# Thirty-two identity products taken out of TensorE's order ahead of the FFN

## What was changed

All calls of `warm_up`, its definition, its constant and its semaphore go. The products of zeros, all other products, and their order stay; the other engines' programs are the same.

```diff
-WARM = 24
...
-            def warm_up(i):
-
-                if i == WARM:
-                    pe.wait_ge(lora_added, 1)
-                pe.matmul((pL[2] if i < WARM else pL[0])[:, 0, 0:P], ident[:], ident[:], start=True, stop=True).then_inc(warm_mm, 1)
...
                 if b0 is not None:
                     context(b0)
-                if s == 1:
-                    warm_up(15)
-                    warm_up(16)
                 if s == 2:
                     soma_rows(4)
-                if s == 0:
-                    warm_up(5)
...
                 if s == 0:
-                    warm_up(7)
                     small_rows(1)
                 if s == 2:
                     language_products(0)
                     language_products(1)
-                    warm_up(28)
...
                 if s == 0:
-                    warm_up(9)
-                    warm_up(10)
                     lora_products(0)
...
-                if s == 2:
-                    warm_up(31)
                 if b3 is not None:
                     down(b3, 4)
                 if s == 2:
                     hidden_rows(4)
-                if s == 1:
-                    warm_up(18)
-                    warm_up(19)
                 if b0 is not None:
                     mods(b0, 1)
...
             hidden_rows(0)
             centre_wout()
-            warm_up(0)
             soma_rows(0)
-            warm_up(1)
-            warm_up(2)
-            warm_up(3)
             turn_blend()
             hidden_rows(1)
             small_rows(0)
-            warm_up(4)
             for s in range(13):
                 body(s)
```

More of the change, by code:

```diff
@@ L227, in build @@
             "bmax_done", "halfb_done", "n2_done", "gd_done", "alpha_done", "alpha_rows_done", "centre_done", "blend_done"))
-        warm_mm, ld_x1, ld_rows = sem("warm_mm"), sem("ld_x1"), sem("ld_rows")
+        ld_x1, ld_rows = sem("ld_x1"), sem("ld_rows")
         cold_done, heat_mm, late_mm = sem("cold_done"), sem("heat_mm"), sem("late_mm")
@@ L1064, in body @@
                     up(b3, 6)
-                if s == 2:
-                    warm_up(27)
                 if b3 is not None:
@@ L1080, in body @@
                     language_products(1)
-                    warm_up(28)
                 if b3 is not None:
                     down(b3, 0)
-                if s == 0:
-                    warm_up(8)
                 if s == 11:
@@ L1089, in body @@
                     small_rows(2)
-                if s == 2:
-                    warm_up(29)
                 if s == 0:
-                    warm_up(9)
-                    warm_up(10)
                     lora_products(0)
-                if s == 1:
-                    warm_up(17)
                 if s == 11:
@@ L1101, in body @@
                     language_products(2)
-                    warm_up(30)
                 if b3 is not None:
@@ L1119, in body @@
                     hidden_rows(4)
-                if s == 1:
-                    warm_up(18)
-                    warm_up(19)
                 if b0 is not None:
                     mods(b0, 1)
-                if s == 1:
-                    warm_up(20)
                 if b3 is not None:
@@ L1129, in body @@
                 if s == 1:
-                    warm_up(21)
                     lora_products(2)
-                    warm_up(22)
                 if b1 is not None:
@@ L1144, in body @@
                 if s == 0:
-                    warm_up(11)
                     soma_rows(1)
@@ L1151, in body @@
                 if s == 1:
-                    warm_up(23)
                     lora_products(3)
@@ L1175, in body @@
                     warm_late(1)
-                if s == 0:
-                    warm_up(12)
                 if s == 1:
                     soma_rows(3)
-                if s == 0:
-                    warm_up(13)
                 if s == 10:
@@ L1185, in body @@
                     warm_late(12)
-                if s == 0:
-                    warm_up(14)
                 if s == 10:
@@ L1194, in body @@
                     warm_late(5)
-                if s == 1:
-                    warm_up(24)
                 if b2 is not None:
```

## The program it belongs to

```python
# layer 0: gates, 8 leaky scans over time per feature, a gated output, a norm
ctx = causal_ema(x, tau_ctx)
wg = sigmoid(concat([x, ctx]) @ Wg.T + bg);  gated = x * wg
h1 = gelu(x @ Wn1.T + bn1)                       # 32 wide
mod = 0.5 + sigmoid(h1 @ Wn2.T + bn2)            # 8 wide
traces = [causal_ema(gated * mod[..., d], tau_raws[d]) for d in range(8)]
temporal = sum_d(traces[d] * softmax(blend, axis=0)[d])
gate = sigmoid(temporal @ Wtemp.T + btemp)
soma = gelu(x @ Wsoma.T + bsoma)
x = x + layernorm((soma * gate) @ Wout.T) * gamma + beta
# layer 1: a shared and a chosen expert FFN (512 wide), mixed by a small gate
x = x + w0 * expert_ffn(x, type_label) + w1 * shared_ffn(x)
# layer 2: a LoRA product and an embedding, both chosen by language
x = x + (x @ A[lang].T) @ B[lang].T + emb[lang]
# layer 3: pooling with masked softmax weights; the scores come from tanh(x @ W1 + b1) @ v
x = x + (softmax(mask(scores)) @ x) / cnt
```

## Baseline

| | before |
|---|---|
| three runs, us | 159.88, 160.42, 160.7 |
| profiled execution, us (its span) | 160.78 (159.0) |
| PE busy | 151.6 us, 95% |
| PEld busy | 136.8 us, 86% |
| DVE busy | 125.7 us, 79% |
| ACT busy | 100.3 us, 63% |
| POOL busy | 98.7 us, 62% |
| granted clock of TensorE, mean | 1.00 |
| share of the chain that ended last, PE | 90% |
| share of that chain, L784 | 4% |

### Its profile

How to read it: one execution, slowest core, us unless ns; L and a number is a source line. 1 busy time by engine, 2 the same in 40 slices (tenths; PEclk the granted TensorE clock), 3 DMA queues, 4 the chain that set the end, 5 groups by cost and what they waited for, 6 DMA issues and landing times.

```text
span 159.0 us, 3360 instructions
## 1 busy us (share of the span) xinstructions
PE 151.6 (95%) x1026; PEld 136.8 (86%) x1026; DVE 125.7 (79%) x278; ACT 100.3 (63%) x243; POOL 98.7 (62%) x118
## 2 busy tenths in 40 slices
PE   7899999998999999999999999999999999999963
PEld 5668778795998999989999999989999999997852
DVE  0677999887999999999999999799974583473662
ACT  3689552669764552548784877578587867754550
POOL 6018985898999889776669876677677425300000
PEclk9999999999999999999999999999999999999999
DMA  4999300000120440251061116201711721311122
GB/s 118 266 360 315 131 4 4 0 0 6 14 117 0 145 160 0 70 175 66 6 196 43 66 37 186 102 20 48 228 68 41 224 77 33 110 70 33 42 99 68
DMA packets 10339, 14.91 MB, mean 94 GB/s; under 512 B 2114, under 2 KB 6082, under 8 KB 10322
## 3 DMA queue, kind: packets, MB, share of 16 engines
q1 hardware_dynamic: 10146, 14.50, 29.2%
q10 hardware_dynamic: 176, 0.20, 0.4%
HBM read 10.23 MB, written 1.05 MB: 71 GB/s over the span
## 4 chain that ended last, share of the span: by engine, by line
PE 90%; DVE 4%; issue 3%; ACT 1%; DVEq 0%; ACTq 0%
PE pAcc L849 17%; PE pL L831 9%; PE pL L832 9%; PE pL L833 9%; PE pPool L1019 5%; PE pL L784 4%; PE pHead L927 3%; PE pAcc L867 3%; PE pAtt L980 3%; PE pTail L946 2%; PE pL L1038 2%; PE pAtt L901 2%; PE pL L799 2%; PE pPool L1002 2%; PE pL L798 2%
## 5 line engine op out<-in xcount | busy, mean ns | idle before, releaser
L1400 DVE TENSOR_TENSOR_SCAN trace<-alpha_t,pHead 128x512 f32<-128x512 f32 x24 | 29.2, 1217 | 0.4
L1426 DVE TENSOR_TENSOR hid<-gact,pL 128x512 f32<-128x512 f32 x32 | 21.3, 670 | 7.0 <-ACT gact L597 6.1
L597 ACT ACTIVATE gact<-pL 128x512 f32<-128x512 f32 x32 | 19.1, 597 | 10.1 <-PE pL L833 9.8
L392 POOL TENSOR_TENSOR ewi_lo<-ew,ewi_hi 128x512 fp32r<-128x512 f32 x16 | 20.5, 1284 | 5.2 <-ACT ewi_hi L606 5.2
L404 POOL TENSOR_TENSOR mix<-mix,trace 128x512 f32<-128x512 f32 x16 | 20.4, 1278 | 0.6 <-DVE trace L1400 0.6
L831 PE MATMUL pL<-x1hi,swi_hi 128*128 128x256 f32 x64 | 20.7, 323 | 0.0
L831 PE MATMUL pL<-x1hi,ewi_hi 128*128 128x256 f32 x64 | 19.4, 304 | 0.0
L1389 DVE TENSOR_TENSOR pHead<-pHead,gated 128x512 f32<-128x512 f32 x24 | 16.6, 691 | 3.1 <-PE pHead L927 2.7
L832 PE MATMUL pL<-x1lo,ewi_hi 128*128 128x256 f32 x64 | 18.0, 282 | 0.0
L833 PE MATMUL pL<-x1hi,ewi_lo 128*128 128x256 f32 x64 | 18.0, 282 | 0.0
L832 PE MATMUL pL<-x1lo,swi_hi 128*128 128x256 f32 x64 | 18.0, 281 | 0.0
(11 more groups left out here) (167 smaller groups left out, 415.1 us busy)
## 6 DMA issues: line engine op xcount, KB each, us to landing
ew<-in_experts SPq DMA_DIRECT2D x8, 512.0 KB, 3.6
ewo<-in_experts SPq DMA_DIRECT2D x8, 256.0 KB, 2.6
mask<-masktab SPq DMA_DIRECT2D x8, 256.0 KB, 2.3
lang<-langtab SPq DMA_DIRECT2D x8, 160.0 KB, 3.0
out<-res SPq DMA_DIRECT2D x8, 128.0 KB, 1.8
xT<-in_xT SPq DMA_DIRECT2D x1, 512.0 KB, 6.8
swi<-in_swi SPq DMA_DIRECT2D x1, 512.0 KB, 7.7
xT<-in_xT SPq DMA_DIRECT2D x1, 384.0 KB, 6.0
```

The costliest lines, as they stand in the source:

```text
L392: pool.tensor_tensor(lo, w, hi.bitcast(F32), ALU.subtract).then_inc(ew_lo, 1)
L597: act.activation(gact[:, j % 2], bank(n, 2 * j)[:, :], ACT.Gelu_apprx_tanh).then_inc(gelu_done, 1)
L1400: dve.tensor_tensor_scan(trace[:, two].rearrange(flat), alpha_t[:, two].rearrange(flat), mod_ps(n, r).rearrange(flat), 0.0, ALU.mult, ALU. ...
L1426: dve.tensor_tensor(hid[:, 2 * j:2 * j + 2], gact[:, j % 2], bank(n, 2 * j + 1)[:, :], ALU.mult).then_inc(hid_done, 1)
```

## Expected

Between 12 and 36.5 us VectorE was taken to set the pace, with TensorE and VectorE both full behind 40 us. Gains of 0.9 + 0.4 + 1.3 = 2.6 us gave 160.4 - 2.6 = 157.8 us, range 156.4 to 159.5.

## Measured

Run time went down by 0.67%.

The changed kernel takes 159.65 us, the median of 13 executions (158.55 to 161.03), against 160.78 us (159.88 to 163.42) for 13 of the kernel before: ratio 0.9933, 95% interval 0.9908 to 0.9958. That is 1.1 us faster where 2.6 were forecast. The profiled execution took 158.75 us, 2.0 less than the 160.78 of before, so it isn't a typical one.

A forecast was written before the change was run, and what follows sets the result against it.

The forecast's parts named there:

- the clock would hold: Before 36.5 us: TensorE staying at its 1.2 GHz level was held unlikely, as the stretch stays over 80% busy.
- the lead would be carried to the end whole: Behind 40 us: TensorE and VectorE are both full, nothing changes, and the 2.6 us reach the end.
- the way to a slower kernel: New gaps put TensorE back at 1.2 GHz: about 173 us; chance of slower by over 0.5% 0.09.
- The price that the prediction gave: At 1.2 GHz, some 19 us of products before 36.5 us take 38; the FFN starts about 13 us later.
- The gain of VectorE's waits: Before the FFN: only VectorE's waits for products behind identities come back, 0.9 + 0.4 + 1.3 = 2.6 us.
- First stage: pPool product of batch 0, 0.96 us late: 0.9 us gained, then bound by ScalarE's spread copies ending at 13.9 us.
- Second stage: Two VectorE waits of 0.20 and 0.23 us, both behind identities: 0.4 us gained.
- Third stage: Seven identities, 1.55 us, stand ahead of the product that VectorE waits 1.28 us for: 1.3 us gained.
- The reading behind the price of the clock: First hidden-row pair took 1.19 us against 0.43 for a later pair, so TensorE starts at its 1.2 GHz level.

The follow-up runs named there:

- stage 0's identities alone: Against the kernel before, only the eight identity products between 11 and 19 us stay, the other 24 are out: 162.37 us, ratio 0.9979.

## Looking back

### Why the prediction was wrong

The forecast was 157.8 us, 2.6 us faster, with 156.4 to 159.5 as range. The kernel came to 159.65 us against 160.78, 1.1 us faster and just above the range. The direction and the mechanism of the gain were right, and two steps failed: that the clock would hold, and that the lead would be carried to the end whole. In the traces used here the granted clock of TensorE is either 1.00, its 2.4 GHz level, or 0.50, its 1.2 GHz level.

**Main cause of the shortfall: TensorE's clock falls to its 1.2 GHz level in most executions.** The prediction named this as the way to a slower kernel and held it unlikely, because TensorE would stay over 80% busy. It did stay so (4.39 to 4.86 us of each five from 15 to 30 us in a trace of the changed kernel), and the clock fell all the same. Of 13 executions of the changed kernel only four kept a mean granted clock of 0.999 or more, and their median is 158.9 us. Eight were at 0.978 or 0.979, with a median of 160.75 us, no faster than the kernel before, which kept at least 0.996 in all of 58 executions. The median of all 13, 159.65 us, lies between the two groups. So of the 1.5 us that it falls short of the forecast, the clock takes about 0.8 (159.65 - 158.9); between the medians of the two groups it is about 1.9. In a trace of a kernel that is the same up to 39 us (a GpSimd subtraction behind that is shortened) the clock was 0.50 from 16.1 to 22.9 us, a pair of 256-column float32 instructions took 1.06 us instead of about 0.6, VectorE waited 1.94 us for the gate made from them, and its first product of batch 2 in the bank pPool, the last one that it had waited for before the change, came 1.49 us later than at full clock. The price that the prediction gave, 13 us for 19 us of real products, was far off too: the clock came back after 6.8 us, and part of the slowdown went into the idle time that the identities had left.

That the missing identities cause it is shown by the kernel before, where it never came; that it isn't one place of them alone was tried by leaving some in. With the first seven of 32 alone in (up to 11 us), 10 of 12 executions were at 0.979 or less. With eight from 11 to 19 us in, 11 of 12 were at 0.989 or less, in its trace the clock fell at 8.9 and at 29.4 us, and the median was 162.37 us. With ten from 19 to 30 us in, 9 of 12 were at 0.989 or less. With 13 put into TensorE's idle gaps, 7 of 12. No set of those tried holds the clock; all 32 do.

The Trainium skill, in "TensorE: Matmul & The Clock Gate", section "What's actually happening", says that the throttled level is the default and that activity releases it, and its table of states ties the lower level to an idle array. The trace agrees on two levels only, 0.50 and 1.00 with mixtures where a microsecond holds a step. It shows no idle time that would go with the fall: in the two microseconds before the one at 16.1 us TensorE's record is busy for 0.96 and 1.00 us, and its timeline marks no idle time from 10.9 us up to the fall. The ends of products in that record are modelled, so it doesn't show how full the array was. What the measurement decides is that busy time in the profile isn't enough to argue that the clock holds.

**The gain of VectorE's waits: 2.6 us forecast, 2.33 found.** Two traces start with transfers that land at different times, so places are counted from a mark that both share, ScalarE's rounding of the weights `swi` behind their transfer (11.30 us before, 10.84 after). Counted so, in two executions at full clock, VectorE is ahead by 2.33 us at its first pPool product of batch 2, the last place where it had waited (36.77 us before, 33.98 after).
- First stage, 0.9 forecast, 0.65 found. ScalarE's six copies of the spreading weights, which this product needs, were named as the bound. They end at 13.45 us after the change, the product starts at 13.50, and VectorE begins at 14.05 with 0.36 us of wait left; the 0.6 us from the copies to VectorE were left out of the sum.
- Second stage, 0.4 forecast, 0.93 - 0.65 = 0.28 found. Both waits went, 0.20 and 0.23 us, but two VectorE scans of the context in this part got longer, one from 1.60 to 1.75 us and one from 1.22 to 1.51.
- Third stage, 1.3 forecast, 2.33 - 0.93 = 1.40 found: the wait of 1.28 us is 0.22, and one of 0.22 us ahead of it is gone. This step was right.

**"The lead is carried to the end" failed.** The prediction held that nothing behind 40 us changes, as TensorE and VectorE are full there. The lead grows to 2.80 us, and falls to 1.71 at the normalisation of batch 1 (44.58 us before, 42.41 after), where VectorE has a new wait of 1.01 us for `rstd`, the factor of the normalisation, that GpSimd makes; at the end of the span 1.54 are left. The prediction left out GpSimd, which was already busy for 9.76 us of the ten from 40 to 50 us in the kernel before. With one GpSimd subtraction of 1.28 us cut to 8 of 512 columns in the changed kernel, the wait is gone and the lead doesn't shrink there (1.32 us before it, 1.30 behind it, in an execution with a clock fall). The same cut in the kernel before gives nothing (ratio 0.9995, 0.9970 to 1.0021).

**In sum:** 2.6 us forecast, 2.33 gained ahead of the FFN, about 1.5 left at the end behind GpSimd (by the medians at full clock 160.78 - 158.9 = 1.9), and in 8 of 13 executions, by their median, the clock takes it all. The median gains 1.1.

**The reading behind the price of the clock.** That TensorE starts at 1.2 GHz was read from a first pair of hidden-row products of 1.19 us against 0.43 for a context pair. The two are products of different lines; the later hidden-row pair of the same size held the chain of waits for 0.68 us. At a granted 0.50 such a pair took 1.17 us in another trace, which speaks for the reading. But the first pair took 0.67 us in the traces of three other kernels, so it doesn't hold for every execution.

Open: what exactly in TensorE's work lets the clock fall, and whether fewer than 32 identities, spread over all of 6 to 36 us, would hold it. More than 13 spread over the whole part weren't tried, nor the last seven (30 to 36 us) alone. What makes one execution fall and another not is open too. How long TensorE waits for the second transfer of xT at about 8 us doesn't decide it alone: 2.10, 1.50 and 0.61 us in the three traces with a fall, 1.19, 0.65 and 0.58 in three without, of kernels that lack some or all identities. The kernel with the eight from 11 to 19 us alone has the highest median, and why was not shown: in its one trace, with two falls, VectorE waits for TensorE again, 0.96 us at the pPool product of batch 0 and 1.06 at the first of batch 2, which starts at 38.85 us where the kernel before has 36.77. No trace of the changed kernel itself holds a fall; its place at 16 us is taken from the kernel that differs from it only behind 39 us.

### What to carry to other kernels

Before products that compute nothing are taken out, look at the granted clock of many executions and not of one profile: the single trace at 1.00 showed a clean 2 us gain (0.46 us of it chance) that two thirds of the executions don't have. Such products may be free where they fill idle time and cost most where another engine waits behind them, so ask of each which it is, but count executions again when some are kept: here no part of the 32 that was tried held the clock. When a lead is won ahead of a full stage, follow it through every engine that is full there, not only the two that the wait named.

### What the runs showed of the hardware that was not expected

- The clock fell while TensorE's record was full: 1.00 us busy in the microsecond from 15 us on, and again 1.00 in that from 28 us on, ahead of a fall at 29.4 us in the kernel with stage 0's identities alone.
- The falls differ in length: 6.8 us in one trace (16.1 to 22.9 us), 3.4 us in two others (16.8 to 20.2, 8.9 to 12.3 and 29.4 to 32.8 us). The means of whole executions gather at steps: most of those under 0.996 are at 0.989, 0.978 to 0.979 or 0.968.
- Half the clock for 6.8 us cost 1.49 us on VectorE where TensorE had idle time to absorb some of it.
- The granted clock reads 1.00 from 0 us on in every trace, though the first pair of hidden-row products took 1.19 us in the traces of before and after and a later pair of its size 0.67. In three other traces the first pair took 0.67 as well, and in the kernel with stage 0's identities alone a pair at a granted 0.50 took 1.17. So the record does not show the level in which the kernel starts.
